# The last sample's end placed among the image stage's transforms, group statistics by sums on ScalarE, and a sum's evacuation one exponential later

**Profile.** How to read it: one execution, slowest core, us unless ns; L and a number is a source line. 1 busy time by engine, 2 the same in 40 slices (tenths; PEclk the granted TensorE clock), 3 DMA queues, 4 the chain that set the end, 5 groups by cost and what they waited for, 6 DMA issues and landing times. The chain is left out here.

```text
span 5958.0 us, 56171 instructions
## 1 busy us (share of the span) xinstructions
PE 5216.5 (88%) x11680; PEld 2146.1 (36%) x11680; DVE 5365.7 (90%) x4895; ACT 3178.3 (53%) x3625; POOL 5405.1 (91%) x2340
## 2 busy tenths in 40 slices
PE   6889998888998989889888888999888899987588
PEld 2333333333333333333333333333333333333232
DVE  4899999999999999999999999999999999999584
ACT  3555555555555555555555555555555555555341
POOL 4999999999999999999999999999999999999500
PEclk8999999999999999999999999999999999999797
DMA  4554444445444444544545445454544544455126
GB/s 111 121 127 101 119 115 120 108 109 133 105 116 109 120 121 103 126 120 100 122 120 120 106 111 132 102 118 110 120 116 104 130 114 106 113 124 122 40 62 170
DMA packets 288927, 677.30 MB, mean 114 GB/s; under 512 B 126453, under 2 KB 126869, under 8 KB 286325
## 3 DMA queue, kind: packets, MB, share of 16 engines
q1 hardware_dynamic: 285108, 665.29, 45.7%
q10 hardware_dynamic: 3520, 9.44, 0.5%
HBM read 575.86 MB, written 48.23 MB: 105 GB/s over the span
## 5 line engine op out<-in xcount | busy, mean ns | idle before, releaser
L733 POOL TENSOR_TENSOR state<-du,bt 128x1024 f32<-128x1024 f32 x1536 | 3591.2, 2359 | 55.5 <-PE ypsum L476 54.4
L476 PE MATMUL ypsum<-state,ident 128*128 128x512 f32 x6144 | 2984.6, 625 | 287.4 <-POOL state L741 179.3
L690 ACT ACTIVATE decay<-delta,aneg 128x1024 f32<-128x1024 f32 x1536 | 1704.6, 1113 | 1366.2 <-DVE state L964 1018.7
L958 DVE TENSOR_TENSOR_SCAN decay<-decay,state 128x1024 f32<-128x1024 f32 x832 | 1901.1, 2285 | 72.1 <-ACT decay L690 54.0
L476 PEld LDWEIGHTS ypsum<-state,ident 128*128 128x128 f32 x6144 | 1199.1, 200 | 1827.4 <-issue 1461.1
L741 POOL TENSOR_TENSOR state<-state,ct 128x1024 f32<-128x1024 f32 x704 | 1659.7, 2358 | 48.7 <-DVE state L958 48.5
L958 DVE TENSOR_TENSOR_SCAN state<-decay,state 128x1024 f32<-128x1024 f32 x704 | 1604.3, 2279 | 19.2 <-ACT decay L690 18.9
L964 DVE TENSOR_TENSOR state<-decay,ct 128x1024 f32<-128x1024 f32 x832 | 1015.2, 1220 | 65.5 <-DMA ct<-bc_d 4.8
L364 PE MATMUL mp<-xpad,r 96*96 96x512 f32 x1152 | 534.0, 596 | 2.5 <-DVE x L923 0.9
L364 PE MATMUL ma<-yn,selj 128*96 128x512 f32 x768 | 341.8, 595 | 3.2 <-ACT yn L631 2.1
L471 PE MATMUL ypsum<-yn,ident 128*128 128x512 f32 x384 | 236.6, 748 | 105.2 <-ACT yn L631 103.8
(11 more groups left out here) (174 smaller groups left out, 3614.0 us busy)
## 6 DMA issues: line engine op xcount, KB each, us to landing
bt<-bc_d SPq DMA_DIRECT2D x2048, 128.0 KB, 2.9
ct<-bc_d SPq DMA_DIRECT2D x2048, 128.0 KB, 4.4
du<-r SPq DMA_DIRECT2D x192, 128.0 KB, 2.4
bc_d<-r SPq DMA_DIRECT2D x64, 256.0 KB, 3.0
xin<-in_x SPq DMA_DIRECT2D x33, 384.0 KB, 3.9
du<-xrev SPq DMA_DIRECT2D x96, 128.0 KB, 2.4
du<-xwrap SPq DMA_DIRECT2D x96, 128.0 KB, 2.4
x3d<-x SPq DMA_DIRECT2D x32, 384.0 KB, 3.9
```

The source lines that it names most:

```text
L476: last = nc.tensor.matmul(ypsum[:, HALF * h:HALF * (h + 1)], ident[:, :], state[u % STATE_RING][:, HALF * h:HALF * (h + 1)], start=(m == 0 ...
L690: nc.scalar.activation(decay[u % DECAY_RING][:, :], delta[:, j, :], ACT.Exp, scale=aneg[:, j, n:n + 1]).then_inc(exp_done, 1)
L733: nc.gpsimd.tensor_tensor(state[u % STATE_RING][:, :], du[:, j, :], bt[m][:, :], ALU.mult).then_inc(dbu_done, 1)
L958: V.tensor_tensor_scan(h if pool_weighs(u) else d, d, h, 0.0, ALU.mult, ALU.add).then_inc(scan_done, 1)
```

**Starting point.**

- median of 3 runs: 5951.45 us (5950.42 to 5951.89)
- the profiled execution: 5959.83 us, span 5958.0 us
- TensorE busy: 5216.5 us (88%)
- VectorE busy: 5365.7 us (90%)
- ScalarE busy: 3178.3 us (53%)
- GpSimd busy: 5405.1 us (91%)
- granted TensorE clock, mean: 0.934

**Task.**

```python
x = x + _L0_conv_ref(_gn(x), ...)   # 3x3 convolution, its weights mixed from 8 experts per sample
x = x + _L1_conv_ref(_gn(x), ...)   # selective scan over the image in 4 directions, 16 states each
x = x + _L2_conv_ref(_gn(x), ...)   # max of shifted differences, 1x1 convolution, batch norm, GELU
x = x + _L3_conv_ref(_gn(x), ...)   # 1x1 convolution to 24 channels, FFT and fractional Fourier
                                    # transforms, magnitude and phase mixed, inverse, 1x1 to 96

def _gn(v, G=32, eps=1e-05):
    g = v.reshape(B_, G, C_ // G, H_, W_)
    m = jnp.mean(g, axis=(2, 3, 4), keepdims=True)
    s = jnp.var(g, axis=(2, 3, 4), keepdims=True)
    return ((g - m) / jnp.sqrt(s + eps)).reshape(v.shape)

# _L1: the scan
delta = jax.nn.softplus(dts + dt_projs_bias[None, :, :, None])
def step(h, inp):
    d, u, Bt, Ct = inp
    dA = jnp.exp(d[..., None] * A)
    h = dA * h + (d * u)[..., None] * Bt[:, :, None, :]
    y = jnp.einsum('bkdn,bkn->bkd', h, Ct)
    return (h, y)
```

**Modification.**

- The block of layers 0 to 2 now ends with the last sum; its last post steps are issued inside the block of `layer_3`, each engine's at chosen places among the transforms of the first half. The image loads of half 0 no longer wait for the last sample, those of half 1 do. The tiles that these steps use are kept over both blocks; the buffers for the results are 7 instead of 9 and are those kept tiles; the order of the steps of the image stage is changed too.
- Group statistics: a sum comes out of an operation that runs anyway (VectorE's additions with `accum_out`) or, for norm 1, out of a copy on ScalarE; the squared deviations are a `Square` with a bias and `accum_out` on ScalarE. `bn_stats`, `bn_aggr` and the steps behind them are gone from VectorE.
- Steps on two halves of 512 that read two PSUM banks (`Abs`, softplus sum, GELU, residual of layer 2) are one step on 1024.
- The low-rank product of delta is one matmul a half instead of two; two small transfers bring the second direction's rows beside the first's.
- A finished PSUM sum is copied out one exponential later.
- Slots in `AT` move by a few places. GpSimd weighs every odd unit but 11 and 35, before and after.

```diff
-AT = {... 'pool': {'du2': 18, 'du0': 82, 'du1': 95}, ...}
+AT = {... 'pool': {'du2': 22, 'du0': 80, 'du1': 92}, ...}
 def pool_weighs(u):
-    return u % 2 == 1 and u % 24 != 11
+    return u % 2 == 1 and u not in (11, 35)
...
+                if s == AT["sync"]["dt"]:
+                    passed_step(prea, b, "xt1")
+                    for n in range(2):
+                        at = 64 * n + 2 * STATES
+                        sp.dma_start(xb[at + RANK + 1:at + 2 * RANK + 1, 0, :], xb[at:at + RANK, 1, :]
+                                     ).then_inc(dt_in, 16)
...
-                job(bank, steps, b, f"dt{j}{h}", [(t[:, :], dtw[:, j, f, :], xb[:, f, HALF * h:HALF * (h + 1)])
-                                                  for f in range(2)], [(vsteps, f"dl{j}{h}")])
+                job(bank, steps, b, f"dt{j}{h}", [(t[:, :], dtw[:, j, :], xb[:, 0, HALF * h:HALF * (h + 1)])],
+                    [(vsteps, f"dl{j}")])
...
-            def tail(b, p):
-                for s in range(SLOTS):
-                    post(b, p, s)
+            def last_post(name):
+                for s in range(AT["act"][name], AT["act"][name] + STEP_SLOTS.get(name, 1)):
+                    post(NB - 1, (NB - 1) % 2, s)
+            last.post["act"], last.evacuate = last_post, evacuate
...
+            def squares(steps, psteps, b, n, bank, dst, src):
+                v = sm[:, n - 1, :]
+                wait_step(act, psteps, b, f"ga{n}")
+                nc.scalar.activation(v[:, NEGMEAN:NEGMEAN + 1], bank[0:C, 0:1], ACT.Copy, scale=-1.0).then_inc(steps.sem, 1)
+                wait_step(act, steps, b, f"mg{n}")
+                nc.scalar.activation(dst, src, ACT.Square, bias=v[:, NEGMEAN:NEGMEAN + 1],
+                                     accum_out=v[:, SQUARES:SQUARES + 1]).then_inc(steps.sem, 1)
...
+                if s == at["su1"]:
+                    wait(act, x_in, b * 16 + 16)
+                    wait_step(act, prep, b - 1, "cv1")
+                    nc.scalar.activation(xpad[:, 1:1 + HH, 1:1 + WW], hw(xin[:, :]), ACT.Copy,
+                                         accum_out=sm[:, 0, SUM0:SUM0 + 1]).then_inc(prea.sem, 1)
...
                 for n in range(5):
-                    if s == 2 * (PASS * (n + 1) + SUM_LAG - 1) + 1:
+                    if s == 2 * (PASS * (n + 1) + SUM_LAG):
                         evacuate(i, n)
...
-            def stats(steps, b, n, img):
-                v = sm[:, n - 1, :]
-                for h in range(2):
-                    V.bn_stats(v[:, 6 * h:6 * h + 6], img[:, HALF * h:HALF * (h + 1)]).then_inc(steps.sem, 1)
-                dve.drain()
-                V.bn_aggr(v[:, 12:14], v[:, 0:12]).then_inc(steps.sem, 1)
+            def add_and_sum(out, bank, add, n, h):
+                return V.scalar_tensor_tensor(out, bank, 1.0, add, ALU.mult, ALU.add,
+                                              accum_out=sm[:, n - 1, SUM0 + h:SUM0 + h + 1])
...
-        ROOM = 9
-        room = [sb(f"room{i}", [128, L]) for i in range(ROOM)]
+        room = end.room
+        ROOM = len(room)
...
-            for s in range(0, 3):
-                turn_rows(0, s)
+            end.post["dve"]("cb0")
+            end.post["dve"]("cb1")
+            end.post["dve"]("nm3")
+            turn_rows(0, 0)
+            end.post["dve"]("m0")
+            end.post["dve"]("m1")
+            end.post["dve"]("x3")
+            turn_rows(0, 1)
+            end.post["dve"]("nm4")
+            turn_rows(0, 2)
             angle(0, 0)
             turn_rows(0, 3)
             angle(0, 1)
```

More of the change, by code:

```diff
@@ L50, in wait_step, with gn_v, gn_a @@
     wait(eng, steps.sem, steps.value(b, name))
[L53 to L65, removed]
+def gn_v(n):
+    return [f"{s}{n}" for s in ("n1", "n2", "n3", "nb")]
+def gn_a(n):
+    return [f"{s}{n}" for s in ("mg", "sq", "ln", "ex")]
+SOFT = ("ab", "ee", "el")
+PRE_V = gn_v(1) + ["pa", "po", "r1", "rr", "cv0", "cv1"] + gn_v(2) + ["s1", "b1", "dl0", "dl1"]
+PRE_A = (["su1"] + gn_a(1) + ["xp", "er", "wl", "w0", "w1"] + gn_a(2) + ["xs0", "xs1", "xs2", "xf0", "xf1", "xs3",
+         "xt0", "xt1", "xd"] + [f"{s}{j}" for j in range(2) for s in SOFT])
 PRE_G = ["du0", "du1"]
@@ L330, in body @@
                         pre(i + 1, 1 - p, s)
-            def tail(b, p):
-                for s in range(SLOTS):
-                    post(b, p, s)
-                passed(x_in, 16 * NB + 16)
-                passed(x3_out, 16 * NB)
-                passed(x1_out, 16 * NB)
+            def last_post(name):
+                for s in range(AT["sync"][name], AT["sync"][name] + STEP_SLOTS.get(name, 1)):
+                    post(NB - 1, (NB - 1) % 2, s)
+            last.post["sync"] = last_post
             sp.dma_start(xin[:, :], x_of(0)).then_inc(x_in, 16)
@@ L496, in fillers, with last_post @@
                     pre(i + 1, 1 - p, s)
[L498 to L502, removed]
+            def last_post(name):
+                for s in range(AT["pe"][name], AT["pe"][name] + STEP_SLOTS.get(name, 1)):
+                    post(NB - 1, (NB - 1) % 2, s)
+            last.post["pe"] = last_post
             for s in range(SLOTS):
                 pre(0, 0, s)
-            samples_loop(pe, body, tail)
+            samples_loop(pe, body)
+            for u in range(UNITS - SUM_LAG, UNITS):
+                sum_states(NB - 1, (NB - 1) % 2, u)
         @block.scalar
@@ L613, in late @@
             def late(b, p, s):
-                for h in range(2):
-                    if s == AT["act"][f"z2{h}"]:
-                        magnitude(latea, latep, b, 2, h)
+                if s == AT["act"]["z2"]:
+                    magnitude(latea, latep, b, 2)
                 for part in range(2):
@@ L779, in _ @@
                 inputs(0, 0, u)
-            samples_loop(pool, body, tail)
+            samples_loop(pool, body)
+            for u in range(UNITS - WEIGH_LAG, UNITS):
+                weigh(NB - 1, (NB - 1) % 2, u)
         @block.vector
@@ L980, in fillers, with last_post @@
                     pre(i + 1, 1 - p, s)
-            def tail(b, p):
-                for s in range(SLOTS):
-                    post(b, p, s)
+            def last_post(name):
+                for s in range(AT["dve"][name], AT["dve"][name] + STEP_SLOTS.get(name, 1)):
+                    post(NB - 1, (NB - 1) % 2, s)
+            last.post["dve"] = last_post
             for s in range(SLOTS):
@@ L1056, with layer_3 @@
 TILES = [(s, h) for h in range(2) for s in range(SPEC)]
-OUTS = [(g, h) for g in range(FRAC) for h in range(2)]
 DFT_FRAC, DFT_FFT, DFT_IFRAC, DFT_IROW, DFT_IFFT = 0, 3, 6, 9, 12
 PHA, MAGF, MAGW, CONV0, CONV1, MAGS = range(6)
-def layer_3(nc, NB, a, x3d, x1d, y24d, out):
+def layer_3(nc, NB, a, x3d, x1d, y24d, out, end):
     NW = NB * WW
@@ L1136, in _, with load_images @@
         def _(sp):
+            def load_images(h, n):
+                sp.dma_start(xf[:, n, half(h)], quad(x1d, n)[:, half(h)]).then_inc(x_in[n][h], 16)
+            load_images(0, 2)
             sp.dma_start(dft[:], a["dft"]).then_inc(dft_in, 16)
-            for h in range(2):
-                for n in range(2, 6):
-                    sp.dma_start(xf[:, n, half(h)], quad(x1d, n)[:, half(h)]).then_inc(x_in[n][h], 16)
-            for n in range(2):
-                for h in range(2):
-                    sp.dma_start(xf[:, n, half(h)], quad(x1d, n)[:, half(h)]).then_inc(x_in[n][h], 16)
+            for n in (3, 4, 5, 0, 1):
+                load_images(0, n)
             for dst, name in WEIGHTS:
@@ L1155, in load_y @@
                              ).then_inc(ys_in[b % ROOM], 16)
-            for b in range(ROOM):
+            load_x3(0)
+            wait_step(sp, end.pov, NB - 1, "cb1")
+            sp.sem_inc(waits_passed)
+            for b in range(1, 5):
+                load_x3(b)
+            end.post["sync"]("x3")
+            end.post["sync"]("x1")
+            sp.wait_ge(end.x1_out, 16 * NB)
+            for n in (2, 3, 4, 5, 0, 1):
+                load_images(1, n)
+            sp.wait_ge(end.x3_out, 16 * NB)
+            sp.sem_inc(waits_passed)
+            for b in range(5, ROOM):
                 load_x3(b)
@@ L1212, in plain @@
             def plain(h):
+                if h == 0:
+                    pe.wait_ge(end.y_out, 6 * NB)
                 pe.wait_ge(w_in, 16 * len(WEIGHTS))
@@ L1255, in new_magnitude @@
                     pe.wait_ge(mixed_done, 2 * h + 2)
-                    parts = [(kron[:, MAGW, k, g, :], mixed[:, k, half(h)]) for k in range(2)]
+                    parts = [(kron[:, MAGW, k, g, :], mixed[:, k, :]) for k in range(2)]
                 else:
@@ L1283, in project @@
                 pair = 3 if b < BH else b % 4
+                if b == 0:
+                    wait_step(pe, end.poa, NB - 1, "c1")
                 if b < BH:
@@ L1296, in project @@
                 last.then_inc(conv2_done, 1)
+            end.post["pe"]("cb0")
+            end.post["pe"]("cb1")
+            end.post["pe"]("ga3")
```

(45 more changed lines are left out.)

456 lines of the change are left out of this document (231 added, 225 removed).

**Estimate beforehand.** The prediction took GpSimd to set the pace while samples run, and VectorE to be the chain from the last remainder until 5816 us. Sum: 5951 - 65 (waits) - 33 (end) = 5853 us, range 5812 to 5900.

**Outcome.** Change in run time: -1.6%.

| | before | changed |
|---|---|---|
| median (4 runs each) | 5951.67 us (5950.42 to 5953.52) | 5856.3 us (5854.59 to 5857.6) |
| ratio, 95% interval | | 0.9838 (0.9823 to 0.9854) |
| span of the profiled execution | 5958.0 us | 5853.7 us |
| GpSimd's last operation ends | 5591.2 us | 5514.2 us |
| from there to the end of the span | 366.8 us | 339.5 us |

The account below looks back on a forecast made before the run.

Parts of the forecast that it names:

- GpSimd sets the pace: While the samples run: one sample takes 171.77 us, with GpSimd busy 168.57 to 168.92 us and VectorE 160.86 to 161.24 us.
- 97.8 us of waits: GpSimd's waits over 5100 us: 55.4 us before input products, 42.4 us before weighings; two thirds, 65 us, expected back.
- VectorE gets about 9 us a sample lighter: Per sample, eight 0.67 us statistics, four 0.2 us aggregations and small steps leave VectorE; ScalarE gains about 5 us.
- The waits that the forecast meant: GpSimd's waits in the samples' stretch; the statistics of groups 4 and 2 were said to lie right ahead of them.
- The strongest way to the other side: In samples, four full-image squares delay exponentials; GpSimd waits 4 us more each, making about 6045 us; slower given 0.04.
- The end: Last sample's remainder: first angle step moves from 5670.5 to about 5640 us, right behind the fourth normalisation; 33 us gained.
- Start and closing stretch unchanged: Start the same to about 3 us; closing 65 us stays, TensorE at granted clock 0.50 for 54.92 us of work.

**Why the total came out as forecast, and the reason given for it did not hold.**

The changed kernel takes 5856.3 us where the forecast said 5853 us, ratio 0.9838 to the kernel before. The main cause: GpSimd, which sets the pace of the samples, waited 104.2 us for scans and sums in the kernel before and 30.2 us in the changed one, which ended the samples' stretch 77.0 us sooner; and this took the new statistics on ScalarE together with another order of the steps around them. Once the statistics were there, the later copy of a finished sum (the evacuation) gave 44 us against the kernel before and the new slots 39 us, of 95 us in all. With the statistics alone moved to ScalarE, in the kernel before, it took 5959.9 us (ratio 1.0009), with the later evacuation alone 5958.1 us (1.0007), with both 5907.5 us (0.9925), and with the statistics and the new slots 5912.2 us (0.9937).

- *GpSimd sets the pace, and its 97.8 us of waits (in 5100 us) are all there is to win; two thirds of it, 65 us, come back.* The size held: 74 us fewer waits over the whole span. Two more profiles of the same samples' stretch, in kernels that differ only in the end, have 45.2 and 55.3 us of waits left and end it 64 and 54 us sooner than the kernel before, so 77 us is the best of three and 65 us is their mean.
- *They come back because VectorE gets about 9 us a sample lighter.* This is the step that failed. VectorE got 7.3 us a sample lighter (233.8 us in all; the read-outs of the sums took 12.7 us back). But with this relief alone GpSimd's waits stayed at 102.9 us. The waits that the forecast meant did go: GpSimd's two weighings behind the statistics of groups 4 and 2 had waited 34.9 us in all and waited no more. Others came in their place: its first 31 operations in each sample, which had waited 0.7 us in all, now waited 42.7 us. VectorE's waits for ScalarE's exponentials rose from 72.9 to 318.5 us, more than it had been freed of. ScalarE runs its instructions in order, and the exponentials came behind other work: 131.6 of the 318.5 us lie behind evacuations (35.7 us in the kernel before), 92.3 us behind the new squares, 42.7 us behind the load that sets ScalarE up for exponentials again after the GELU. At one evacuation ScalarE stood idle 2.64 us for TensorE's sum, and the scan behind it 2.33 us.
- *The strongest way to the other side: ScalarE's squares hold back the exponentials.* Its mechanism is in the trace: behind the square of the first normalisation a scan waited some 3 us in each sample. But it was only part of what held exponentials back, and in sum the kernel with the statistics alone neither gained nor lost, where this way asked for 4 us more a sample. That it is what made GpSimd wait early in each sample is likely, not shown: no run moved the squares alone.
- *The evacuation one exponential later* got no term in the sum. In the changed kernel it is worth about 23 to 25 us by the whole times (5881.1 us without it, 0.9877 against 0.9838); in the profiles GpSimd's end moves by 3.5 to 26.7 us, depending on which of three kernels with the changed samples' stretch it is set beside. In the kernel with the statistics alone it cut ScalarE's waits for sums from 190.9 to 85.7 us and gave 52 us. Alone, with VectorE heavy, it moved GpSimd's waits from scans (48.7 to 25.8 us) to TensorE's sums (55.5 to 86.0 us) and gave nothing.
- *The slots* got no term either. With the statistics on ScalarE the new slots ended the samples' stretch 48 us sooner (5592.5 to 5544.3 us). With the statistics on VectorE the rest of the change is harmful: the changed kernel with VectorE's statistics put back took 6041.0 us, 185 us more than the changed kernel and 87 us more than the kernel before, and with the early evacuation put back as well 6089.1 us. Whether the slots do this, or the merged steps and the halved low-rank product, was not told apart. The statistics and the rest fit each other, and the price of taking one part out of the changed kernel is not what this part brought.
- *The end: the first angle step comes right behind the fourth normalisation, at about 5640 us, 30 to 35 us, say 33.* Mechanism right, size off: in the profile the step came 51.9 us behind GpSimd's end instead of 79.3 us, 27.4 us sooner. The forecast put it 49 us behind that end. It missed that TensorE waits for the transforms' 960 KB of matrices ahead of the combination, which does not read them: the combination started 4.85 us behind the evacuation, and 0.06 us behind it when that wait was moved. With that wait moved the angle step came after 48.9 us, but a kernel that keeps the wait (the evacuation put back early) has 47.6 us, so it is not shown that this wait is the missing 3 us. With the last sample's remainder put back alone at the end of its block the step came after 75.4 us: the placement gives 23.5 us of the 27.4 us. The other 3.9 us are about what the lighter statistics gave in kernels with the old end (2 to 3 us). From the angle step on nothing was gained: 287.6 us against 287.5 us.
- *Start and closing stretch unchanged.* Both held: GpSimd's first operation at 75.46 and 75.99 us, the last 64 matmuls 54.92 us at a granted clock of 0.50 in both.

So the total came out by luck: a relief that alone gives nothing was counted for 65 us, and the slots and the evacuation, which make it count, were not counted at all; the error at the end was small. What stays open is how the 74 us divide among the single slots, what in the rest of the change makes VectorE's statistics so dear, and why TensorE's sums, for which GpSimd waits 28.6 to 53.8 us, differ by 25 us between kernels with the same instructions in that stretch.

**What to carry to other kernels.**

When a helper engine is relieved, look at what it waits for next before counting the relief: here 224.5 us less work on VectorE became 245.6 us more waiting for ScalarE, which had got part of the work and ran its exponentials behind copies that waited for TensorE and behind the new squares. In an engine that runs in program order, try an operation that others wait for ahead of one that itself waits: here this gave 52 us once VectorE was relieved, and nothing (0.07% slower) before that. Look at where in the period the waits lie and not only at their sum: 104.2 and 102.9 us were different waits. And measure parts of such a schedule both ways, alone in the old kernel and taken out of the new one: here the statistics were worth 0 us the one way and 185 us the other.

**What the runs showed that was not expected.**

The time of the samples' stretch of one and the same instruction sequence lay between 5514.2 and 5537.4 us in three kernels that differ only behind it, while the runs of the first of them agreed within 3.0 us (5854.59 to 5857.6 us). The runs of the other two did not: 5887.6 to 5900.53 us, with the fastest profiled, and 5850.11 to 5869.58 us, with the slowest profiled. So part of the difference lies between runs of one kernel. GpSimd's operations took the same time in sum (5400.2 to 5402.2 us busy); the waits for TensorE's sums differed, 28.6 to 53.8 us. An effect of 5 us, like that of the moved wait, is to be read at the place itself (the matmul 0.06 us behind the copy instead of 4.85 us) and not from the total, and one of 25 us, like that of the evacuation in the changed kernel, is no more than this spread in any one pair of profiles.
